# A Mamba stage on one Trainium2 core: table loads in two blocks, decays five states ahead, two additions moved to ScalarE

## The chip, the cores and the metric

The kernel runs on one core of one Trainium2 chip. The metric is the device time of one execution in microseconds (us). The core has five engines that each work through their own queue in order and wait for each other on semaphores: TensorE (PE in the profile, with its weight loads as PEld), VectorE (DVE), ScalarE (ACT), GpSimd (POOL) and SyncE (SP), which only issues DMAs here.

## The reference, cut to what matters

The model is a small vision tower: token embedding, linear attention, a mixture of experts, a bidirectional Mamba layer, a quantised MLP, two more attention layers and two more mixtures of experts, on 16 items of 129 tokens and 192 features. The change touches the Mamba layer alone. For each direction it computes, with inner width 384 and 16 states:

```
u, z = split(x @ in_w.T)                      # 384 wide each
uc = silu(conv_b + sum_k pad(u)[k:k+L] * conv_w[:, k])        # 4 taps
dt, B, C = split(uc @ xproj_w.T, [12, 16, 16])
dt = softplus(dt @ dt_w.T + dt_b);  A = -exp(A_log)
h_n = exp(dt * A_n) * h_n(previous token) + dt * uc * B_n     # per state n
y = sum_n h_n * C_n + uc * D_skip
out = (y * silu(z)) @ out_w.T
```

## The kernel before

The stage `mamba` works through 16 passes t (8 tiles of two items forward, then 8 backward). In a pass the 384 channels lie as three chunks of 128 partitions by 258 tokens, so a whole array is 128 x 774. Each pass runs over 16 states n; s = 16 t + n counts the states through. For one state the work goes round the engines:

- TensorE, `broadcast(s)`: one matmul spreads B_n over the partitions into the one bank `b_ps`. It waits until VectorE has read the bank for the state before.
- VectorE, `inject(s)`: dtu times `b_ps` into `inject_ps` (two buffers). `scan(s)`: the recurrence over the tokens, from `decay` and `inject_ps` into `state`. Its order is inject(s+1), scan(s); at n = 2 it also gates the pass before (`gate`).
- ScalarE, `decays(s)`: three Exp activations, one per chunk, into one of DECAY_BUFS buffers, issued DECAY_LEAD states ahead.
- GpSimd: state times C_n into `seen`; TensorE, `add_seen`: two matmuls with the identity add `seen` up in `y_ps`, SUM_LAG = 3 states later.

Into this loop other passes' work is laid in pieces, one a state, by a list written out by hand, `SLOTS`: u, conv, xd and dt of pass t+2, z of pass t+1, out of pass t-1. TensorE computes a piece into `work_ps`, one bank; ScalarE copies it out. TensorE's piece w waits until ScalarE has read every piece before it (`work_read`). TensorE's order in a state is broadcast(s+2), add_seen(s-3), at n = 2 `add_skip` (six matmuls that wait for `gate`), then the piece. ScalarE's order is decays, one step of the softplus for pass t+1, the reading of the piece, and at n = 6 (`TABLES_AT`) a block: Ln for pass t+1, then Silu of `uc` (pass t+2) and of `sz` (pass t). Exp, Ln and Silu each need a table load on ScalarE. The softplus is max(x, 0) + log1p(exp(-|x|)), the last as a short series for small arguments and as Ln for large ones; GpSimd adds the parts (`series`, `add_high`, `step_size`, `step_input`) behind states 5, 7, 8 and 9. Before the first pass the same pieces run one after the other (START for pass 0, AFTER for pass 1).

Of the kernel before, what the change touches and what calls it, by code (L numbers as in the profile page):

```python
# [15 lines left out]
ALU = mybir.AluOpType  # L16
# [1456 lines left out]
MT = MG * N  # L1473
# [5 lines left out]
DECAY_BUFS = 5  # L1479
PARTS_BUFS = 3  # L1480
DECAY_LEAD = 3
# [14 lines left out]
def mamba(nc, dram, xn, mout, weights, ident, sel, loaded, count):  # L1496
# [42 lines left out]
    def back(t):  # L1539
        return t >= MTILES  # L1540

    square_scale, square_bias, square_rest = log1p_series()
    with Stage(nc, "mamba") as st:
# [37 lines left out]
        with st.block() as block:  # L1581
# [17 lines left out]
            def _(pool):  # L1599
# [38 lines left out]
                def step_size(t):  # L1638
                    pool.wait_ge(sem["own_step"], 4 * t + 4)
# [12 lines left out]
                pool.wait_ge(sem["log_ready"], 3)  # L1652
                series(0)
                add_high(0)
                step_size(0)
                step_input(0)
# [115 lines left out]
            def _(act):  # L1772
# [106 lines left out]
                square(0)  # L1879
                logarithm(0)  # L1880
# [7 lines left out]
                for t in range(PASSES):  # L1888
                    for n in range(STATES):
# [26 lines left out]
            def _(dve):  # L1916
# [46 lines left out]

                inject(0)
# [1171 lines left out]
```

## Time and profile before

| | us |
|---|---|
| median of 3 runs | 2825.51 |
| lowest and highest of them | 2824.55, 2836.91 |
| the profiled execution | 2828.78 |
| its span, first to last instruction | 2827.0 |
| stage `mamba`: first matmul, first scan, last scan, last gate (start) | 683.57, 750.99, 1509.9, 1515.2 |
| busy over the whole span: PE, DVE, ACT, POOL | 2253.8, 1444.2, 1032.0, 1135.3 |

The profile is of one execution. The Mamba stage is 832 us of its span, so a pass takes some 48 us of the time; the other stages are not touched by the change. A row of a timeline gives the start, the duration, the engine, the line, the operation and its operands, and in brackets how long the engine had been idle before it and what released it.

### The profile page before, as it was taken

The page shows a single profiled execution, that of the slowest core. Times are in us where ns is not written, and L with a number is a line of the kernel's source. Part 1 is how long each engine was busy: PE and PEld are TensorE (multiplying, and loading weights), DVE is VectorE, ACT ScalarE, POOL GpSimd, SP SyncE. Part 2 cuts the span into 40 slices and gives each one's busy share as a digit, 9 for nine tenths or more (in the row PEclk, how much of TensorE's full clock was granted, in tenths as well). Part 3 has the DMA queues.
Part 4 walks back from the last instruction along what each step waited for, and adds up shares of the span by engine and source line. Part 5 has one row for each costly group of instructions (what it writes and reads, how often), then busy time and mean ns, then how long its engine had stood idle before and what let it go on. Part 6 is the DMA issues. An engine that isn't in the chain of part 4 may idle for free. (4 is left out here: it accounts for less than half of the span.)

```text
span 2827.0 us, 32378 instructions
## 1 busy us (share of the span) xinstructions
PE 2253.8 (80%) x10192; PEld 1556.5 (55%) x10192; DVE 1444.2 (51%) x2290; ACT 1032.0 (37%) x2329; POOL 1135.3 (40%) x903
## 2 busy tenths in 40 slices
PE   6889553976688888888876559969996999945996
PEld 4545422754455555555544328845574767734775
DVE  1344431435289898989896544541144236531222
ACT  2300211321577777777763233321121113311210
POOL 0100045543398888888884100004033235323111
PEclk9788566985699999999997557959897879957998
DMA  9000212332011111111110000031022000051112
GB/s 239 21 1 0 74 50 74 111 112 80 31 46 46 46 46 46 46 46 46 46 46 1 23 10 1 1 78 46 18 65 77 1 0 1 2 153 57 34 34 74
DMA packets 91184, 136.37 MB, mean 48 GB/s; under 512 B 12809, under 2 KB 80537, under 8 KB 86102
## 3 DMA queue, kind: packets, MB, share of 16 engines
q1 hardware_dynamic: 76950, 108.90, 14.1%
q0 software_dynamic: 14080, 25.53, 2.7%
q8 instruction: 84, 1.38, 0.2%
q14 instruction: 70, 0.57, 0.1%
HBM read 91.14 MB, written 46.28 MB: 49 GB/s over the span
## 5 line engine op out<-in xcount | busy, mean ns | idle before, releaser
L1666 POOL TENSOR_TENSOR mamba_seen<-mamba_state,mamba_c_all 128x774 f32<-128x774 f32 x256 | 440.8, 1738 | 106.2 <-DVE mamba_state L1953 102.6
L1953 DVE TENSOR_TENSOR_SCAN mamba_state<-mamba_decay,mamba_inject_ps 128x774 f32<-128x774 f32 x256 | 450.2, 1759 | 20.0 <-ACT mamba_decay L1867 20.0
L1741 PE MATMUL mamba_y_ps<-mamba_seen,bimamba_ident 128*128 128x387 f32 x1024 | 376.3, 490 | 4.1 <-POOL mamba_seen L1666 3.9
L1867 ACT ACTIVATE mamba_decay<-mamba_dt,mamba_A 128x256 f32<-128x256 f32 x768 | 329.6, 499 | 8.2 <-DVE mamba_state L1953 7.8
L1939 DVE TENSOR_TENSOR mamba_inject_ps<-mamba_dtu,mamba_b_ps 128x774 f32<-128x774 f32 x256 | 248.0, 969 | 108.0 <-PE mamba_b_ps L1727 62.0
L1741 PEld LDWEIGHTS mamba_y_ps<-mamba_seen,bimamba_ident 128*128 128x128 f32 x1024 | 176.5, 192 | 94.9 <-POOL mamba_seen L1666 7.2
L2586 POOL TENSOR_TENSOR collab_keys<-collab_k_all,collab_mixing 108x1548 f32<-108x1548 f32 (+1 forms) x32 | 89.8, 2826 | 139.7 <-issue 82.3
L1302 DVE COPY geluexp_mlp_turned<-geluexp_mlp_turned_ps 128x768 f32<-128x768 f32 x40 | 38.3, 958 | 175.4 <-PE geluexp_mlp_turned_ps L1226 175.4
L1184 POOL DMA_INDIRECT geluexp_z<-geluexp_mlp_sent_rows,geluexp_mlp_rows x40 | 38.9, 972 | 189.8 <-DVE geluexp_mlp_sent_rows L1310 184.2
L1217 PE MATMUL geluexp_mlp_hid_ps<-geluexp_up,geluexp_mlp_xt 96*128 x320 | 112.3, 494 | 0.2 <-issue 0.2
L1184 POOL DMA_INDIRECT grouped_z<-grouped_mlp_sent_rows,grouped_mlp_rows x80 | 77.8, 972 | 79.6 <-DVE grouped_mlp_sent_rows L1310 56.8
L962 POOL DMA_INDIRECT grouped_xs<-grouped_x_tok,grouped_pos x68 | 65.9, 969 | 94.3 <-issue 94.0
L1184 POOL DMA_INDIRECT shared_z<-shared_mlp_sent_rows,shared_mlp_rows x40 | 38.9, 972 | 153.0 <-DVE shared_mlp_sent_rows L1310 150.9
L1702 PE MATMUL mamba_work_ps<-mamba_upad,mamba_diag 128*128 128x258 f32 x384 | 97.4, 398 | 3.2 <-ACT mamba_uc L1795 1.7
L1727 PE MATMUL mamba_b_ps<-mamba_parts,bimamba_sel 128*128 128x258 bf16 x256 | 71.8, 281 | 32.9 <-DVE mamba_inject_ps L1939 32.8
L2843 PE MATMUL collab_s_ps<-collab_keys,collab_q_all 108*128 108x387 f32 (+1 forms) x256 | 96.1, 499 | 0.8 <-PEq L67 0.8
L1217 PE MATMUL grouped_mlp_hid_ps<-grouped_up,grouped_mlp_xt 96*128 (+1 forms) x320 | 90.2, 405 | 7.5 <-DVE grouped_mlp_hid L1296 4.8
L1296 DVE TENSOR_TENSOR grouped_mlp_hid<-grouped_mlp_hid_ps,grouped_mlp_s 128x128 f32<-128x128 f32 x80 | 23.3, 292 | 141.2 <-ACT grouped_mlp_s L1280 132.8
L1284 ACT ACTIVATE geluexp_mlp_hid<-geluexp_mlp_hid_ps 128x768 f32<-128x768 f32 x40 | 32.4, 811 | 168.1 <-PE geluexp_mlp_hid_ps L1217 168.1
L1697 PE MATMUL mamba_work_ps<-xn,bimamba_in_w_f 96*128 96x258 f32 x192 | 61.0, 446 | 40.4 <-ACT bimamba_mout L1820 16.1
L1702 PEld LDWEIGHTS mamba_work_ps<-mamba_upad,mamba_diag 128*128 128x128 f32 x384 | 75.1, 197 | 28.1 <-ACT mamba_uc L1795 3.6
L1235 PE MATMUL geluexp_mlp_y_ps<-geluexp_down,geluexp_mlp_turned 128*128 x480 | 84.8, 327 | 0.8 <-DVE geluexp_mlp_sent_rows L1310 0.7
(653 smaller groups left out, 4810.6 us busy)
## 6 DMA issues: line engine op xcount, KB each, us to landing
mamba_c_all<-mamba_c SPq DMA_DIRECT2D x32, 1032.0 KB, 5.5
grouped_xs<-embed_empty SPq DMA_DIRECT2D x1, 7760.0 KB, 36.3
grouped_mlp_rows<-grouped_xs SPq DMA_DIRECT2D x20, 388.0 KB, 3.4
grouped_x_tok<-grouped_z SPq DMA_DIRECT2D x16, 384.0 KB, 6.4
geluexp_up<-in_geluexp_up SPq DMA_DIRECT2D x1, 4608.0 KB, 25.6
geluexp_down<-in_geluexp_down SPq DMA_DIRECT2D x1, 4608.0 KB, 36.1
shared_xs<-embed_empty SPq DMA_DIRECT2D x1, 3880.0 KB, 52.4
geluexp_xs<-embed_empty SPq DMA_DIRECT2D x1, 3880.0 KB, 39.9
```

The source lines that it names most:

```text
L1184: pool.indirect_dma_start(out=z, out_offset=bass.IndirectOffsetOnAxis(ap=rows[:, q % 3, b % FETCH, D:D + 1].bitcast(mybir.dt.uint32), axis=0),
L1217: mm = pe.matmul(hid_ps[:, b % 2, a, 0:part], xt[0:r, b % 2, j, :], up[0:r, j, ds(e * W + a * part, part)], start=(j == 0), stop=(j == 1))
L1235: mm = pe.matmul(y_ps[:, 0:D], turned[:, b % 2, u, :], down[:, ds(e * (U * D) + u * D, D)], start=(u == 0), stop=(u == U - 1))
L1666: pool.tensor_tensor(seen[:, s % SEEN_BUFS].rearrange("p (c n) -> p c n", c=IC), state[:, s % STATE_BUFS].rearrange("p (c n) -> p c n", c=IC),
L1702: mm = pe.matmul(out.rearrange("p (b n) -> p b n", b=MG), diag[:, back(t), c, k, :], upad[:, c, :, shift:shift + N], start=(k == 0), stop= ...
L1727: pe.matmul(b_ps[:, 0:MT], sel[:, n, :], parts[:, t % PARTS_BUFS, :], start=True, stop=True).then_inc(sem["b_done"], 1)
L1741: mm = pe.matmul(y_ps[:, i, 0:PART], ident[:], seen[:, s % SEEN_BUFS, i * PART:(i + 1) * PART], start=False, stop=(n == STATES - 1))
L1867: ins = act.activation(decay[:, buf, c, :, a:b], by_item(dt[:, t % 2])[:, c, :, a:b], ACT.Exp, scale=A[:, back(t), c, n:n + 1])
L1939: dve.tensor_tensor(by_item(inject_ps[:, s % 2, 0:FLAT]), by_item(dtu[:, t % 2]), b_ps[:, 0:MT].rearrange("p (b n) -> p b n", b=MG).unsque ...
L1953: dve.tensor_tensor_scan(flat[0], flat[1], flat[2], 0.0, ALU.mult, ALU.add).then_inc(sem["scanned"], 1)
L2586: pool.tensor_tensor(keys[0:R[j], b % 2, j], k_all[0:R[j], j, item(b)].unsqueeze(1).broadcast_to([R[j], H, N]), mixing[0:R[j], j, :].unsqu ...
L2843: mm = pe.matmul(s_ps[:, i, 0:PER * N], q_all[0:R[j], j, patches(b)], keys[0:R[j], b % 2, j, i * PER:(i + 1) * PER, :].rearrange("p h n -> ...
```

## The change

Five things change in `mamba`:

1. The order of the pieces: z moves from slots 9 to 11 to slots 4, 6 and 8, between the convs; out moves from slots 4 and 7 to 10 and 12; the empty slot moves from 8 to 9.
2. ScalarE's block at n = 6 becomes two: Ln at n = 5, both Silus at n = 7, each with Exp work of `decays` behind it.
3. Decays run five states ahead in seven buffers, not three ahead in five.
4. The softplus's two additions of a constant go from GpSimd to ScalarE, as Identity activations with a bias, one behind Square and one behind Ln. For pass 0 what is left of GpSimd's chain goes to VectorE.
5. On TensorE the piece of n = 2 goes ahead of `add_skip`, and the pieces of START use `work_ps` and `b_ps` in turn, so that a piece waits for the read of the piece two before it.

```diff
-DECAY_BUFS = 5
+DECAY_BUFS = 7
-DECAY_LEAD = 3
+DECAY_LEAD = 5
...
-    SLOTS = [("u", 0), ("u", 1), ("u", 2), ("conv", 0), ("out", 0), ("conv", 1), ("conv", 2), ("out", 1),
-             None, ("z", 0), ("z", 1), ("z", 2), ("xd", 0), ("dt", 0), ("dt", 1), ("dt", 2)]
+    SLOTS = [("u", 0), ("u", 1), ("u", 2), ("conv", 0), ("z", 0), ("conv", 1), ("z", 1), ("conv", 2),
+             ("z", 2), None, ("out", 0), ("xd", 0), ("out", 1), ("dt", 0), ("dt", 1), ("dt", 2)]
-    TABLES_AT = 6
+    LOG_AT = 5
+    SILU_AT = 7
...
+        def bank(w):
+
+            return b_ps if w < len(START) and w % 2 else work_ps
...
                 def series(t):
-                    pool.wait_ge(sem["soft_step"], 6 * t + 5)
-                    pool.tensor_scalar(poly[:], poly[:], square_rest, None, ALU.add).then_inc(sem["own_step"], 1)
-                    pool.wait_ge(sem["own_step"], 4 * t + 1)
+                    pool.wait_ge(sem["soft_step"], 8 * t + 6)
                     pool.tensor_tensor(poly[:], poly[:], low[:], ALU.mult).then_inc(sem["own_step"], 1)
 
                 def add_high(t):
-                    pool.wait_ge(sem["soft_step"], 6 * t + 6)
-                    pool.tensor_scalar(high[:], high[:], minus_log, None, ALU.add).then_inc(sem["own_step"], 1)
-                    pool.wait_ge(sem["own_step"], 4 * t + 3)
+                    pool.wait_ge(sem["soft_step"], 8 * t + 8)
                     pool.tensor_tensor(relu[:], relu[:], high[:], ALU.add).then_inc(sem["own_step"], 1)
...
                     w = number[kind, t, c]
-                    if w:
+                    if w > len(START):
                         pe.wait_ge(sem["work_read"], w)
+                    elif w >= 2:
+                        pe.wait_ge(sem["work_read"], w - 1)
...
+                        if piece_at(t, n):
+                            piece(*piece_at(t, n))
                         if n == SUM_LAG - 1:
                             add_skip(t)
-                        if piece_at(t, n):
-                            piece(*piece_at(t, n))
...
                     act.activation(poly[:], low[:], ACT.Square, bias=series_bias, scale=square_scale).then_inc(
                         sem["soft_step"], 1)
+                    act.wait_ge(sem["soft_step"], 8 * t + 5)
+                    act.activation(poly[:], poly[:], ACT.Identity, bias=series_rest).then_inc(sem["soft_step"], 1)
...
                     act.activation(high[:], high[:], ACT.Ln, bias=one).then_inc(sem["soft_step"], 1)
+                    act.wait_ge(sem["soft_step"], 8 * t + 7)
+                    act.activation(high[:], high[:], ACT.Identity, bias=minus_log).then_inc(sem["soft_step"], 1)
...
-                        if n == TABLES_AT:
-                            if t < LAST:
-                                logarithm(t + 1)
+                        if n == LOG_AT and t < LAST:
+                            logarithm(t + 1)
+                        if n == SILU_AT:
                             if t + 2 <= LAST:
                                 silu_u(t + 2)
                             silu_z(t)
```

ScalarE before, in pass 1 from the decays issued at n = 6 on. `mamba_uc` at L1795 is the reading of conv 2, `mamba_high` the Ln, `mamba_uc` and `mamba_sz` at L1848 and L1852 the two Silus, `mamba_mout` the reading of out 1.

```order
L1867 ACTIVATE mamba_decay<-mamba_dt,mamba_A 128x2x128 x3
L1795 ACTIVATE mamba_uc<-mamba_work_ps,bimamba_cols_f 128x258
L1844 ACT_TABLE_LOAD
L1844 ACTIVATE mamba_high<-mamba_high,mamba_consts 128x774
L1848 ACT_TABLE_LOAD
L1848 ACTIVATE mamba_uc<-mamba_uc 128x774
L1852 ACTIVATE mamba_sz<-mamba_sz 128x774
L1867 ACT_TABLE_LOAD
L1867 ACTIVATE mamba_decay<-mamba_dt,mamba_A 128x2x128 x3
L1820 ACTIVATE bimamba_mout<-mamba_work_ps 96x258
```

The same place of the change, from the decays issued at n = 5 on; `mamba_uc` at L1798 is the reading of conv 1 and then of conv 2, `mamba_sz` at L1820 the reading of z 1, L1851 the new Identity.

```order
L1874 ACTIVATE mamba_decay<-mamba_dt,mamba_A 128x2x128 x3
L1798 ACTIVATE mamba_uc<-mamba_work_ps,bimamba_cols_f 128x258
L1849 ACT_TABLE_LOAD
L1849 ACTIVATE mamba_high<-mamba_high,mamba_consts 128x774
L1851 ACTIVATE mamba_high<-mamba_high,mamba_consts 128x774
L1874 ACT_TABLE_LOAD
L1874 ACTIVATE mamba_decay<-mamba_dt,mamba_A 128x2x128 x3
L1820 ACTIVATE mamba_sz<-mamba_work_ps 128x258
L1874 ACTIVATE mamba_decay<-mamba_dt,mamba_A 128x2x128 x3
L1798 ACTIVATE mamba_uc<-mamba_work_ps,bimamba_cols_f 128x258
L1855 ACT_TABLE_LOAD
L1855 ACTIVATE mamba_uc<-mamba_uc 128x774
```

Between the reading of a conv and that of the next piece there were three table loads, three activations and one state's decays; now, between conv 1 and z 1, there are two loads, the Ln, the Identity and one state's decays, and a second block begins behind conv 2. The change has 15 table loads more on ScalarE in all (86 for 71).

TensorE before, in pass 1, from conv 2 (n = 6) to z 0 (n = 9); `mamba_b_ps` is the broadcast, `mamba_y_ps` add_seen, L1715 and L1717 the piece out 1, L1697 z 0.

```order
L1702 MATMUL mamba_work_ps<-mamba_upad,mamba_diag 128x258 x4
L1727 MATMUL mamba_b_ps<-mamba_parts,bimamba_sel 128x258
L1741 MATMUL mamba_y_ps<-mamba_seen,bimamba_ident 128x387 x2
L1715 MATMUL mamba_work_ps<-mamba_gated,bimamba_out_w_f 96x258 x3
L1717 MATMUL mamba_work_ps<-xn,bimamba_ident 96x258
L1727 MATMUL mamba_b_ps<-mamba_parts,bimamba_sel 128x258
L1741 MATMUL mamba_y_ps<-mamba_seen,bimamba_ident 128x387 x2
L1727 MATMUL mamba_b_ps<-mamba_parts,bimamba_sel 128x258
L1741 MATMUL mamba_y_ps<-mamba_seen,bimamba_ident 128x387 x2
L1697 MATMUL mamba_work_ps<-xn,bimamba_in_w_f 128x258 x2
```

The same engine of the change, from z 0 (n = 4, L1698) over conv 1 (L1703) and z 1 to conv 2 (n = 7).

```order
L1698 MATMUL mamba_work_ps<-xn,bimamba_in_w_f 128x258 x2
L1730 MATMUL mamba_b_ps<-mamba_parts,bimamba_sel 128x258
L1744 MATMUL mamba_y_ps<-mamba_seen,bimamba_ident 128x387 x2
L1703 MATMUL mamba_work_ps<-mamba_upad,mamba_diag 128x258 x4
L1730 MATMUL mamba_b_ps<-mamba_parts,bimamba_sel 128x258
L1744 MATMUL mamba_y_ps<-mamba_seen,bimamba_ident 128x387 x2
L1698 MATMUL mamba_work_ps<-xn,bimamba_in_w_f 128x258 x2
L1730 MATMUL mamba_b_ps<-mamba_parts,bimamba_sel 128x258
L1744 MATMUL mamba_y_ps<-mamba_seen,bimamba_ident 128x387 x2
L1703 MATMUL mamba_work_ps<-mamba_upad,mamba_diag 128x258 x4
```

Before, the piece that waits for ScalarE's block is z 0, with the empty slot ahead of it; now conv 2 waits for the reading of z 1, which stands behind ScalarE's first block, and the broadcast of the next state stands behind conv 2.

VectorE of the change, ahead of its first inject (before, nothing stood there; the four operations and two additions were GpSimd's).

```order
L1973 TENSOR_TENSOR mamba_poly<-mamba_poly,mamba_low 128x774
L1975 TENSOR_TENSOR mamba_relu<-mamba_relu,mamba_high 128x774
L1977 TENSOR_TENSOR mamba_dt<-mamba_poly,mamba_relu 128x774
L1980 TENSOR_TENSOR mamba_dtu<-mamba_dt,mamba_uc 128x774
L1947 TENSOR_TENSOR mamba_inject_ps<-mamba_dtu,mamba_b_ps 128x774 x2
```

The four operations are the softplus's and dtu's of pass 0.

## Rows read from the trace of the kernel before

**Rows 1.** Waits of VectorE, 751 to 1512 us: in total, times, longest.

```profile
DVE mamba_inject_ps L1939 <- PE mamba_b_ps L1727: 62.0, 84, 15.5
DVE mamba_state L1953 <- ACT mamba_decay L1867: 20.0, 14, 1.6
```

**Rows 2.** Timeline of VectorE: start, duration, instruction, [idle before <-releaser].

```profile
1150.53 0.97 DVE L1939 TENSOR_TENSOR mamba_inject_ps<-mamba_dtu,mamba_b_ps 128x774 f32<-128x774 f32 x1 [0.21 <-PE mamba_b_ps L1727]
...
1163.16 0.97 DVE L1939 TENSOR_TENSOR mamba_inject_ps<-mamba_dtu,mamba_b_ps 128x774 f32<-128x774 f32 x1 [0.52 <-PE mamba_b_ps L1727]
...
1171.38 1.77 DVE L1953 TENSOR_TENSOR_SCAN mamba_state<-mamba_decay,mamba_inject_ps 128x774 f32<-128x774 f32 x1 [1.42 <-ACT mamba_decay L1867]
...
1186.59 0.97 DVE L1939 TENSOR_TENSOR mamba_inject_ps<-mamba_dtu,mamba_b_ps 128x774 f32<-128x774 f32 x1
...
1189.27 0.97 DVE L1939 TENSOR_TENSOR mamba_inject_ps<-mamba_dtu,mamba_b_ps 128x774 f32<-128x774 f32 x1
...
1198.31 0.97 DVE L1939 TENSOR_TENSOR mamba_inject_ps<-mamba_dtu,mamba_b_ps 128x774 f32<-128x774 f32 x1 [0.21 <-PE mamba_b_ps L1727]
```

**Rows 3.** Timeline of TensorE, pass t = 8.

```profile
1161.04 1.91 PE L1702 MATMUL mamba_work_ps<-mamba_upad,mamba_diag 128*128 128x258 f32 x8
...
1162.79 0.27 PE L1727 MATMUL mamba_b_ps<-mamba_parts,bimamba_sel 128*128 128x258 bf16 x1
...
1162.89 1.47 PE L1741 MATMUL mamba_y_ps<-mamba_seen,bimamba_ident 128*128 128x387 f32 x4
...
1164.20 1.47 PE L1715 MATMUL mamba_work_ps<-mamba_gated,bimamba_out_w_f 128*96 128x258 f32 x6
...
1167.47 1.47 PE L1741 MATMUL mamba_y_ps<-mamba_seen,bimamba_ident 128*128 128x387 f32 x4
...
1171.61 1.14 PE L1697 MATMUL mamba_work_ps<-xn,bimamba_in_w_b 96*128 96x258 f32 x4 [2.67 <-ACT bimamba_mout L1820]
```

**Rows 4.** Timeline of ScalarE, same pass; the last row is of the next.

```profile
1163.05 0.48 ACT L1795 ACTIVATE mamba_uc<-mamba_work_ps,bimamba_cols_b 128x258 f32<-128x258 f32 x1 [1.49 <-PE mamba_work_ps L1702]
...
1163.54 1.28 ACT L1844 ACT_TABLE_LOAD   x1
...
1164.83 0.94 ACT L1844 ACTIVATE mamba_high<-mamba_high,mamba_consts 128x774 f32<-128x774 f32 x1
...
1165.79 1.28 ACT L1848 ACT_TABLE_LOAD   x1
...
1168.69 1.28 ACT L1867 ACT_TABLE_LOAD   x1
...
1169.99 1.30 ACT L1867 ACTIVATE mamba_decay<-mamba_dt,mamba_A 128x256 f32<-128x256 f32 x3
...
1171.20 0.36 ACT L1820 ACTIVATE bimamba_mout<-mamba_work_ps 96x258 f32<-96x258 f32 x1
...
1191.60 0.93 ACT L1827 ACTIVATE mamba_high<-mamba_poly,mamba_consts 128x774 f32<-128x774 f32 x1
```

**Rows 5.** Timeline of TensorE, first pass (t = 0).

```profile
790.93 1.31 PE L1697 MATMUL mamba_work_ps<-xn,bimamba_in_w_f 96*128 96x258 f32 x4 [2.61 <-ACT mamba_sz L1817]
...
794.83 1.22 PE L1697 MATMUL mamba_work_ps<-xn,bimamba_in_w_f 96*128 96x258 f32 x4
```

**Rows 6.** Busy time by stretch; the last three columns are PEclk, DMA share, GB/s.

```profile
791.80:795.10 3.30, 3.30 (x8) 1.83 (x6) 3.27 (x3) 1.85 (x5) 3.30 (x3) 0.50 0.00 0
810.00:1508.00 698.00, 611.73 (x2390) 377.83 (x2389) 636.97 (x488) 531.22 (x1118) 594.08 (x373) 1.00 0.14 45
```

**Rows 7.** Timeline of GpSimd and VectorE at the stage's start.

```profile
685.50 3.34 POOL L1607 MEMSET mamba_decay<- 128x3870 f32 x1
...
731.82 1.82 POOL L1649 TENSOR_TENSOR mamba_dtu<-mamba_dt,mamba_uc 128x774 f32<-128x774 f32 x1
...
750.11 0.97 DVE L1939 TENSOR_TENSOR mamba_inject_ps<-mamba_dtu,mamba_b_ps 128x774 f32<-128x774 f32 x1 [15.46 <-PE mamba_b_ps L1727]
```

**Rows 8.** Costliest groups on the page: TensorE's sum over the states.

```profile
L1741 PE MATMUL mamba_y_ps<-mamba_seen,bimamba_ident 128*128 128x387 f32 x1024 | 376.3, 490 | 4.1 <-POOL mamba_seen L1666 3.9
```

More of the change, by code:

```diff
@@ L1626, in series @@
                 def series(t):
-                    pool.wait_ge(sem["soft_step"], 6 * t + 5)
-                    pool.tensor_scalar(poly[:], poly[:], square_rest, None, ALU.add).then_inc(sem["own_step"], 1)
-                    pool.wait_ge(sem["own_step"], 4 * t + 1)
+                    pool.wait_ge(sem["soft_step"], 8 * t + 6)
                     pool.tensor_tensor(poly[:], poly[:], low[:], ALU.mult).then_inc(sem["own_step"], 1)
                 def add_high(t):
-                    pool.wait_ge(sem["soft_step"], 6 * t + 6)
-                    pool.tensor_scalar(high[:], high[:], minus_log, None, ALU.add).then_inc(sem["own_step"], 1)
-                    pool.wait_ge(sem["own_step"], 4 * t + 3)
+                    pool.wait_ge(sem["soft_step"], 8 * t + 8)
                     pool.tensor_tensor(relu[:], relu[:], high[:], ALU.add).then_inc(sem["own_step"], 1)
                 def step_size(t):
-                    pool.wait_ge(sem["own_step"], 4 * t + 4)
+                    pool.wait_ge(sem["own_step"], 2 * t + 2)
                     if t >= 2:
@@ L1651, in _ @@
                 residue(0)
[L1652 to L1656, printed above, removed]
                 residue(1)
@@ L1689, in piece @@
                     w = number[kind, t, c]
-                    if w:
+                    if w > len(START):
                         pe.wait_ge(sem["work_read"], w)
+                    elif w >= 2:
+                        pe.wait_ge(sem["work_read"], w - 1)
+                    if w < len(START) and kind in ("conv", "dt"):
+                        source = ("u", t, c) if kind == "conv" else ("xd", t, 0)
+                        pe.wait_ge(sem["work_read"], number[source] + 1)
                     side = weights[back(t)]
-                    out = work_ps[:, 0:MT]
+                    out = bank(w)[:, 0:MT]
                     if kind in ("u", "z"):
@@ L1724, in broadcast @@
                         pe.wait_ge(sem["parts_ready"], t + 1)
+                    if s == 0:
+                        pe.wait_ge(sem["work_read"], len(START))
                     if s:
@@ L1783, in piece @@
                     w = number[kind, t, c]
-                    src = work_ps[:, 0:MT]
+                    src = bank(w)[:, 0:MT]
                     cols = weights[back(t)]["cols"]
@@ L1829, in exponent_low @@
                 def exponent_low(t):
-                    act.wait_ge(sem["soft_step"], 6 * t + 1)
+                    act.wait_ge(sem["soft_step"], 8 * t + 1)
                     act.activation(low[:], low[:], ACT.Exp, bias=minus_edge, scale=-1.0).then_inc(sem["soft_step"], 1)
                 def exponent_high(t):
-                    act.wait_ge(sem["soft_step"], 6 * t + 2)
+                    act.wait_ge(sem["soft_step"], 8 * t + 2)
                     act.activation(high[:], high[:], ACT.Exp, bias=minus_edge).then_inc(sem["soft_step"], 1)
                 def square(t):
-                    act.wait_ge(sem["soft_step"], 6 * t + 3)
+                    act.wait_ge(sem["soft_step"], 8 * t + 3)
                     act.activation(poly[:], low[:], ACT.Square, bias=series_bias, scale=square_scale).then_inc(
                         sem["soft_step"], 1)
+                    act.wait_ge(sem["soft_step"], 8 * t + 5)
+                    act.activation(poly[:], poly[:], ACT.Identity, bias=series_rest).then_inc(sem["soft_step"], 1)
                 def logarithm(t):
-                    act.wait_ge(sem["soft_step"], 6 * t + 4)
+                    act.wait_ge(sem["soft_step"], 8 * t + 4)
                     act.activation(high[:], high[:], ACT.Ln, bias=one).then_inc(sem["soft_step"], 1)
+                    act.wait_ge(sem["soft_step"], 8 * t + 7)
+                    act.activation(high[:], high[:], ACT.Identity, bias=minus_log).then_inc(sem["soft_step"], 1)
                 def silu_u(t):
@@ L1879, in _ @@
                 square(0)
+                act.wait_ge(sem["log_ready"], 3)
                 logarithm(0)
@@ L1962, in gate @@
                                       ALU.mult).then_inc(sem["gated_ready"], 1)
+                dve.wait_ge(sem["soft_step"], 6)
+                dve.tensor_tensor(poly[:], poly[:], low[:], ALU.mult).then_inc(sem["own_step"], 1)
+                dve.wait_ge(sem["soft_step"], 8)
+                dve.tensor_tensor(relu[:], relu[:], high[:], ALU.add).then_inc(sem["own_step"], 1)
+                dve.wait_ge(sem["own_step"], 2)
+                dve.tensor_tensor(dt[:, 0], poly[:], relu[:], ALU.add).then_inc(sem["dt_ready"], 1)
+                dve.wait_ge(sem["dt_ready"], 1)
+                dve.wait_ge(sem["uc_ready"], 1)
+                dve.tensor_tensor(dtu[:, 0], dt[:, 0], uc[:, 0], ALU.mult).then_inc(sem["dtu_ready"], 1)
                 inject(0)
```

## The prediction

> **What bounds the kernel now.** The page's chain of what ended last covers only the last experts, far behind the change, so I read the Mamba stage from VectorE's waits, then its timeline over one pass, then TensorE's and ScalarE's timelines at the places where VectorE waits. From one inject to the next VectorE needs 2.68 us when nothing holds it (1186.59 to 1189.27), while a full pass lasts 1198.31 - 1150.53 = 47.78 us [rows 2]. Its idle time in that pass is 0.21 + 5 x 0.52 waiting for the broadcast (four rows read like the one at 1163.16) and 1.42 waiting for a decay: 4.23 us. Without it the pass would take 43.55. So VectorE is the bound, and a change can win 4.23 us a pass. Passes 1 to 13 carry every kind of piece, 13 x 4.23 = 55 of the 82 us of waits in the stage [rows 1]; the start (15.46 in one wait [rows 7]) and the first pass have most of the rest. Each wait has its reason in the rows. The 0.52: TensorE's state with a conv takes 0.10 for the broadcast, 1.31 for add_seen, 1.75 for the conv (1161.04 to 1162.79 to 1162.89 to 1164.20 [rows 3]), 3.16 in all, against 2.68; an out piece is four matmuls as well. The 1.42: ScalarE's block from the first load to the next decays is 1169.99 - 1163.54 = 6.45 us [rows 4], more than three states of lead cover.
>
> **The change part by part.** I count from R, the moment at which ScalarE starts to read a conv. The conv started 2.01 before (1161.04, 1163.05), the broadcast behind it at R - 0.26, and VectorE's inject on that at R + 0.11 [rows 2 to 4].
>
> *Order of pieces and add_skip.* The light z (two matmuls, 0.87) now stands between heavy convs: conv and z together take 3.16 + 2.28 = 5.44 for two states, against 5.36. TensorE keeps pace, and the waits of 0.52 at u, conv and out before n = 8 go, about 2.8 us a pass. u ahead of add_skip fills a wait for the gate.
>
> *Lead of five.* VectorE has four states in hand when ScalarE's block starts, 10.7 us, so the 1.42 goes too. All 4.23 are then gone, if nothing else is late. What is late next is the reading of the pieces, since both blocks now stand between two of them.
>
> *First block.* From R, on ScalarE: reading of conv 1 up to the load 0.49, load 1.29, Ln 0.96 (start to next load), Identity 0.96 (no row shows it on 774 columns; taken as Relu with a bias, 0.93 [rows 4], plus 0.03 for its wait on the Ln; bounds 0.48, the same form over a third of the columns, and 1.29, a load), load 1.30, decays 1.21: z 1 is read from R + 6.21 to R + 6.60, and TensorE goes on 0.05 later (1171.20 + 0.36, then 1171.61 [rows 3, 4]), at R + 6.65. What stands there on TensorE is conv 2, and behind it the broadcast. TensorE had finished add_seen at R - 0.26 + 2 x 1.41 + 0.87 = R + 3.43: idle 3.22 us. Conv 2 ends at R + 8.40, and inject starts 0.37 later at R + 8.77. VectorE wanted it two states after R + 0.11, at R + 5.47. A stall of 3.30 us.
>
> *Square's Identity at n = 4.* Between reading conv 0 and z 0 ScalarE has 0.37 + 1.21 + 0.96 + 0.85, so TensorE may start conv 1 at 3.83 after that R; it was ready at 3.43, and its broadcast lets VectorE go at 3.83 + 1.75 + 0.37 = 5.95, wanted at 5.47 or, if VectorE was a little behind, later: 0 to 0.48, I take 0.28.
>
> *Second block.* With T the inject after the stall, conv 2 is read from T - 0.11. Then 0.49, then 2.90 for load and two Silus (1165.79 to 1168.69), 1.30, 1.21: z 2 is read at T + 5.79 to 6.18, out 0 starts at T + 6.23, and its broadcast lets VectorE go at 6.23 + 1.75 + 0.37 = T + 8.35, wanted three states after T, T + 8.04: 0.31. The empty slot at n = 9 hides the rest. Then xd (2.72) costs 0.04 and out 1 (3.16) 0.48.
>
> The pass now waits 0.28 + 3.30 + 0.31 + 0.04 + 0.48 = 4.41 instead of 4.23: +0.2 us, and 0.18 rounded, 13 x 0.2 = **+2.6**. What was won by order and lead comes back in one wait, because `work_ps` is one bank and conv 2 may not start until z 1 is read. The bounds of Identity alone make the stall 2.82 to 3.63, 13 x (-0.3 to +0.5) = -4 to +7 in all.
>
> *Table loads.* A load takes 1.28 and the activation follows 1.29 after the load's start; between an activation's end and the next there are 1.31 [rows 4], and that is in the sum. The Trainium skill (ScalarE: Activation LUTs, section "What ACT_TABLE_LOAD costs") adds a drain of about 1.38 us to the 1.28 of each load; two loads in the first block would by that make the stall 2.7 us longer, and the sum 36 us larger. The rows show no such drain: Ln ends at 1165.77 and its load starts at 1165.79.
>
> *GpSimd's two additions.* They leave GpSimd, and TensorE waited for GpSimd's `seen` 3.9 us in the whole kernel [rows 8]: 0 to -3.9, I take 0. Their price on ScalarE is in the blocks. dtu for the next pass is not awaited in either order.
>
> *Start.* GpSimd clears seven decay buffers, not five: 3.34 x 7/5, +1.3 ahead of ScalarE's first read. Two Identities +1.9, two more states of decays 2 x 1.21 = +2.4. On the other side nine handovers of one bank (from conv end to TensorE's next start some 0.8 us: R - 0.26 to R + 0.54) can be saved, 0 to -7.2. GpSimd's dtu ends at 733.64, the first scan waits until 750.11 + 0.88 for the broadcast behind the z pieces [rows 7]: VectorE's faster sum there is covered by ScalarE's and TensorE's pieces and wins nothing. So -1.6 to +5.6; I take **+1**. The first pass has no out pieces and loses about as much as before, 0 within 1.
>
> *The clock.* In the first pass TensorE stood idle for 2.61 us, and the clock granted right after was 0.50, the 1.2 GHz level [rows 5, 6]; z, broadcast and add_seen then took 794.83 - 790.93 = 3.90 instead of 0.87 + 0.10 + 1.31 = 2.28, a loss of 1.6 us. In the 13 passes behind it the idle time is 2.67 each and the clock stayed at 1.00, 2.4 GHz, to the end of the stage [rows 3, 6]. So a gap of 2.6 to 2.7 us, then work close together, lies where the clock falls once in 14. The change makes the gap 3.22, and behind it stands conv 2 for which VectorE already waits, so that a loss is paid in full. Bounds: none of 14, 0, and all, 14 x 1.6 = 22.4. I take half, **+11.2**.
>
> Sum: 2.6 + 1 + 11.2 = **+15 us**. The profiled execution took 2828.78 us, 2827.0 of span and 1.8 around it; with the change 2843.6. It lies 3.3 above the median of 2825.51, so I predict a median of **2841 us**. A measurement can tell some 0.5% (14 us) from no change, so this is barely slower.
>
> **The rivals.**
> A, *the clock holds*: idle time rises by only 0.55 us and no gap falls. Then the sum is 2.6 + 1: 2829 us, the same. For it speaks that 13 of 14 gaps held; against it that the 14th, the shortest, did not.
> B, *each gap falls*: 2.6 + 1 + 22.4, 2852 us. The Trainium skill (TensorE: Matmul & The Clock Gate, section "Why this matters for your kernels") advises against idle gaps between bursts of matmuls, because the engine drops to the lower rate; the trace agrees at one gap of 14.
> C, *faster*: the first block is a load shorter. If the Exp behind Ln cost no reload (1.30), the stall would be 2.0, the idle gap 1.92, below all that lost the clock, and a pass would wait 3.1: 13 x -1.1 + 1 = -13.6, 2812 us, at the edge of what can be told. It decides from there on: each further 0.1 us off the chain from conv 1's read to z 1's wins 1.3 us, and with the chain 3.3 shorter the time would be 2786. The Trainium skill (ScalarE: Activation LUTs, section "Table sets: the hidden batching unit") lists one set that holds both exp and ln. Against it, the order of the change shows a load between the Identity and the decays, and none of the rows has Exp directly behind Ln.
> D, *dearer blocks*: a load and its wait cost more than the rows give, 2.7 a pass as above, and all gaps fall: 2852 + 36 = 2888.
>
> **How the numbers follow.** The forecast, with a part of the gaps falling (3 to 11, 2834 to 2846), 0.50; A 0.22; B 0.16; C 0.08; D 0.02; the start lands 5 us or more to either side, 0.02. The forecast lies over 2839.6, the bound of slower, where seven gaps or more fall, some 0.6 of its cases. Slower by over 0.5%: 0.30 + 0.16 + 0.02 + 0.01 = 0.49; faster, under 2811.4: most of C, 0.06; same: the rest, 0.45. The range reaches from below A to above B with the Identity's bounds and leaves out C and D: 2822 to 2859.
>
> **What would show it.** In the profile after, VectorE's waits for a decay vanish; its waits for the broadcast are few and one in each pass is about 3.3 us, behind conv 2; TensorE's conv 2 waits some 3.2 us for ScalarE's `sz`; a pass lasts 47.9 us where the clock holds, 1 to 2 us more where it falls; table loads rise by 15. I am wrong if the long wait is under 2 us (then faster), if the granted clock is 1.00 through the stage (A), or if the loads behind Ln take longer than 1.3 us.

## The result and the profile after

The changed kernel took 2856.51 us (median of 5 runs, 2852.19 to 2858.18) against 2825.51 before. The two medians lie 31 us apart; the ratio on record for these runs is 1.0085, 95% interval 1.006 to 1.011, which is 24 us, between 17 and 31. So it is slower, and how much within these bounds stays open. Its profiled execution took 2858.18 us, with a span of 2856.5.

To see where it went I cut the stage at the first matmul, the first scan, the gates in pass 1 and in pass 14 (thirteen full passes lie between), and the start of the last two scans. In us:

| | before | after | difference |
|---|---|---|---|
| first matmul to first scan | 67.4 | 70.6 | +3.2 |
| first scan to the first gate | 61.4 | 65.3 | +3.9 |
| the thirteen full passes | 621.1 | 643.1 | +22.0 |
| from there to the last two scans | 74.8 | 74.8 | 0 |

The stage is 29.1 us longer, and the spans differ by 29.5. Both hold single executions: what lies ahead of the stage, which the change does not touch, was 5.6 longer in this one, and what lies behind it 5.2 shorter, so a few us in any row but that of the passes can be chance. VectorE's waits in the stage after, in total, times and longest, answer to [rows 1]:

```profile
DVE mamba_inject_ps L1947 <- PE mamba_b_ps L1730: 122.0, 59, 29.3
```

No row names a decay any more, while the waits for the broadcast became fewer and twice as long in sum (without the longest one on each side, which stands ahead of the first scan, 46.5 and 92.7 us). VectorE's timeline over two full passes, with the first and the last gate of the thirteen (start, duration, instruction, idle time before it and its releaser), answers to [rows 2]:

```profile
824.98 0.97 DVE L1968 TENSOR_TENSOR mamba_gated<-mamba_y_ps,mamba_sz 128x774 f32<-128x774 f32 x1
...
1183.81 0.97 DVE L1947 TENSOR_TENSOR mamba_inject_ps<-mamba_dtu,mamba_b_ps 128x774 f32<-128x774 f32 x1 [0.38 <-PE mamba_b_ps L1730]
...
1194.23 0.97 DVE L1947 TENSOR_TENSOR mamba_inject_ps<-mamba_dtu,mamba_b_ps 128x774 f32<-128x774 f32 x1 [5.12 <-PE mamba_b_ps L1730]
...
1233.71 0.97 DVE L1947 TENSOR_TENSOR mamba_inject_ps<-mamba_dtu,mamba_b_ps 128x774 f32<-128x774 f32 x1 [0.39 <-PE mamba_b_ps L1730]
...
1242.46 0.97 DVE L1947 TENSOR_TENSOR mamba_inject_ps<-mamba_dtu,mamba_b_ps 128x774 f32<-128x774 f32 x1 [3.44 <-PE mamba_b_ps L1730]
...
1250.86 0.97 DVE L1947 TENSOR_TENSOR mamba_inject_ps<-mamba_dtu,mamba_b_ps 128x774 f32<-128x774 f32 x1 [0.42 <-PE mamba_b_ps L1730]
...
1256.74 0.97 DVE L1947 TENSOR_TENSOR mamba_inject_ps<-mamba_dtu,mamba_b_ps 128x774 f32<-128x774 f32 x1 [0.52 <-PE mamba_b_ps L1730]
...
1282.04 0.97 DVE L1947 TENSOR_TENSOR mamba_inject_ps<-mamba_dtu,mamba_b_ps 128x774 f32<-128x774 f32 x1 [0.38 <-PE mamba_b_ps L1730]
...
1468.12 0.97 DVE L1968 TENSOR_TENSOR mamba_gated<-mamba_y_ps,mamba_sz 128x774 f32<-128x774 f32 x1
```

Two passes that do the same work differ: 1233.71 - 1183.81 = 49.90 us, with a wait of 5.12 in it, and 1282.04 - 1233.71 = 48.33, with 3.44. Of the thirteen passes one alone has the 3.44; twelve have 4.08 to 5.34 in its place. TensorE's timeline in the same two passes answers to [rows 3]; the conv at line 1703 is conv 2:

```profile
1190.34 3.58 PE L1703 MATMUL mamba_work_ps<-mamba_upad,mamba_diag 128*128 128x258 f32 x8 [3.04 <-ACT mamba_sz L1820]
1193.70 0.42 PE L1730 MATMUL mamba_b_ps<-mamba_parts,bimamba_sel 128*128 128x258 bf16 x1
...
1240.24 2.01 PE L1703 MATMUL mamba_work_ps<-mamba_upad,mamba_diag 128*128 128x258 f32 x8 [3.04 <-ACT mamba_sz L1820]
1242.08 0.27 PE L1730 MATMUL mamba_b_ps<-mamba_parts,bimamba_sel 128*128 128x258 bf16 x1
```

In both, conv 2 waits 3.04 us for ScalarE's reading of z 1. It then takes 3.58 us in the one and 2.01 in the other, and the broadcast that VectorE waits for stands behind it. The granted clock of these stretches (third column from the end) answers to [rows 6]:

```profile
1190.70:1194.00 3.30, 3.30 (x10) 2.46 (x9) 0.00 (x0) 0.78 (x2) 2.87 (x2) 0.50 0.62 220
1241.90:1245.20 3.30, 3.30 (x15) 2.16 (x14) 2.70 (x3) 2.83 (x4) 1.58 (x1) 1.00 0.32 135
810.00:1508.00 698.00, 621.12 (x2333) 382.41 (x2334) 613.77 (x471) 566.23 (x1150) 523.55 (x341) 0.97 0.14 44
```

Behind the idle time the clock is 0.50 in the first pass, the 1.2 GHz level, and 1.00 in the second, 2.4 GHz. In twelve of the thirteen passes conv 2 takes 2.54 to 3.81 us instead of 2.01; below these are the passes in which the clock fell. ScalarE's timeline from the reading of conv 1 to that of z 1 answers to [rows 4]:

```profile
1183.69 0.47 ACT L1798 ACTIVATE mamba_uc<-mamba_work_ps,bimamba_cols_b 128x258 f32<-128x258 f32 x1 [0.97 <-PE mamba_work_ps L1703]
1184.18 1.28 ACT L1849 ACT_TABLE_LOAD   x1
1185.48 0.94 ACT L1849 ACTIVATE mamba_high<-mamba_high,mamba_consts 128x774 f32<-128x774 f32 x1
1186.45 0.94 ACT L1851 ACTIVATE mamba_high<-mamba_high,mamba_consts 128x774 f32<-128x774 f32 x1
1187.41 1.28 ACT L1874 ACT_TABLE_LOAD   x1
1188.71 1.31 ACT L1874 ACTIVATE mamba_decay<-mamba_dt,mamba_A 128x256 f32<-128x256 f32 x3
1189.92 0.36 ACT L1820 ACTIVATE mamba_sz<-mamba_work_ps 128x258 f32<-128x258 f32 x1
```

### The profile page after: what moved, and what is told of

Read it like the earlier page. It is cut to its first block and busy times, and to the rows that moved or that the text cites. A ratio compares the mean times of both kernels' runs of the same rounds, so it can differ in the third digit from the quotient of the medians.

```text
span 2856.5 us, 32401 instructions
## 1 busy us (share of the span) xinstructions
PE 2283.9 (80%) x10192; PEld 1574.0 (55%) x10192; DVE 1448.0 (51%) x2294; ACT 1079.4 (38%) x2378; POOL 1062.1 (37%) x867
## 5 line engine op out<-in xcount | busy, mean ns | idle before, releaser
L1703 PE MATMUL mamba_work_ps<-mamba_upad,mamba_diag 128*128 128x258 f32 x368 | 111.6, 455 | 46.8 <-ACT mamba_sz L1820 45.3
L1703 PEld LDWEIGHTS mamba_work_ps<-mamba_upad,mamba_diag 128*128 128x128 f32 x368 | 79.2, 223 | 83.0 <-ACT mamba_sz L1820 62.6
L1184 POOL DMA_INDIRECT grouped_z<-grouped_mlp_sent_rows,grouped_mlp_rows x80 | 77.8, 972 | 82.7 <-DVE grouped_mlp_sent_rows L1310 61.4
L1217 PEld LDWEIGHTS geluexp_mlp_hid_ps<-geluexp_up,geluexp_mlp_xt 96*128 96x128 f32 x320 | 60.5, 193 | 33.6 <-issue 2.4
```

What stands on the lines that cost most here:

```text
L1184: pool.indirect_dma_start(out=z, out_offset=bass.IndirectOffsetOnAxis(ap=rows[:, q % 3, b % FETCH, D:D + 1].bitcast(mybir.dt.uint32), axis=0),
L1217: mm = pe.matmul(hid_ps[:, b % 2, a, 0:part], xt[0:r, b % 2, j, :], up[0:r, j, ds(e * W + a * part, part)], start=(j == 0), stop=(j == 1))
L1703: mm = pe.matmul(out.rearrange("p (b n) -> p b n", b=MG), diag[:, back(t), c, k, :], upad[:, c, :, shift:shift + N], start=(k == 0), stop= ...
```

## The experiments

The theory: with one bank, conv 2 has to wait until ScalarE, behind load, Ln, Identity, load and decays, has read z 1, and the clock that falls behind TensorE's idle time makes the stall longer. The rivals: ScalarE simply has too much work (more loads, two Identities a pass); or the clock is the whole loss. Runs of the kernel before, taken with each group, stand behind each ratio; in the first four they had a median of 2833.19, in the last four of 2828.73, against 2825.51 above. So runs are compared by their ratios. The times that runs 1 to 4 were expected to take count from 2856 for the changed kernel.

**1. The piece read ahead of the decays.** The same instructions, with two readings (z 1 at n = 6, z 2 at n = 8) in another place of ScalarE's queue:

```diff
+                        early = n in (LOG_AT + 1, SILU_AT + 1)
+                        if early and piece_at(t, n):
+                            piece(*piece_at(t, n))
                         if s + DECAY_LEAD < PASSES * STATES:
                             decays(s + DECAY_LEAD)
...
-                        if piece_at(t, n):
+                        if not early and piece_at(t, n):
                             piece(*piece_at(t, n))
```

> The changed kernel with one thing moved: at n = 6 and n = 8 ScalarE reads the piece out of the bank before it computes the decays of that state, not after; the work of every engine is the same. If the cost is the single bank (conv 2 on TensorE waits 3.0 us for the reading of z 1, which stands on ScalarE behind a load, Ln, Identity, another load and the decays), then z 1 is read some 2.5 us earlier (load 1.30 and decays 1.2 no longer ahead of it), the long wait of VectorE falls from 3.4 to 5.3 us to under 1.2, the granted clock falls in 5 or fewer of the 13 full passes, and the time is 2800 to 2830 us. If ScalarE simply has too much to do (47 us more than before), the order of its queue changes nothing and the time stays at 2850 to 2860.

2815.26 us, a ratio of 0.9939 (0.9914 to 0.9965): 0.6% faster than before, and inside the expected 2800 to 2830. On ScalarE z 1 is read ahead of the load, TensorE's conv 2 waits 0.42, and VectorE 0.83 (timelines of this kernel, ScalarE, TensorE, then VectorE from gate to gate):

```profile
1195.47 0.48 ACT L1798 ACTIVATE mamba_uc<-mamba_work_ps,bimamba_cols_b 128x258 f32<-128x258 f32 x1 [0.97 <-PE mamba_work_ps L1703]
...
1199.09 0.37 ACT L1820 ACTIVATE mamba_sz<-mamba_work_ps 128x258 f32<-128x258 f32 x1
1199.47 1.28 ACT L1874 ACT_TABLE_LOAD   x1
...
1199.51 2.01 PE L1703 MATMUL mamba_work_ps<-mamba_upad,mamba_diag 128*128 128x258 f32 x8 [0.42 <-ACT mamba_sz L1820]
...
1183.68 0.97 DVE L1971 TENSOR_TENSOR mamba_gated<-mamba_y_ps,mamba_sz 128x774 f32<-128x774 f32 x1
...
1201.73 0.97 DVE L1950 TENSOR_TENSOR mamba_inject_ps<-mamba_dtu,mamba_b_ps 128x774 f32<-128x774 f32 x1 [0.83 <-PE mamba_b_ps L1730]
...
1230.48 0.97 DVE L1971 TENSOR_TENSOR mamba_gated<-mamba_y_ps,mamba_sz 128x774 f32<-128x774 f32 x1
```

A pass lasts 1230.48 - 1183.68 = 46.80 us, all thirteen alike, with the clock at 1.00. The place of the reading in the queue was the cost; ScalarE's amount of work, which did not change, was not.

**2. TensorE kept busy ahead of conv 2.** The twelve added matmuls write unused columns; the result does not use them.

```diff
+                        if n == SILU_AT and piece_at(t, n):
+                            for _ in range(FILL):
+                                pe.matmul(y_ps[:, 1, PART:PART + 125], ident[:], ident[:, 0:125], start=False,
+                                          stop=False, skip_group_check=True)
```

> The changed kernel with work added on TensorE alone: ahead of the piece of n = 7 (conv 2) twelve matmuls of 125 columns, about 2.5 us, whose results go into unused columns of y_ps; they fill most of the idle time ahead of conv 2 and nothing waits for them. If the clock falls because TensorE stands idle there, and this costs the 1.3 us a pass by which the stall is above 3.44, the clock is granted in full through the full passes (3 falls or fewer), every stall behind conv 2 is 3.4 to 3.6 us, and the time is 2856 - 15 = 2841 (2836 to 2846). If the falls have another cause, or the stall is long for another reason, it stays at 2853 to 2862. If the clock were the whole loss, it would be 2828.

2839.41 us, a ratio of 1.0009 (0.9982 to 1.0037). VectorE's timeline, with the first and the last gate of the thirteen passes:

```profile
810.24 0.97 DVE L1973 TENSOR_TENSOR mamba_gated<-mamba_y_ps,mamba_sz 128x774 f32<-128x774 f32 x1
...
1169.27 0.97 DVE L1952 TENSOR_TENSOR mamba_inject_ps<-mamba_dtu,mamba_b_ps 128x774 f32<-128x774 f32 x1 [3.45 <-PE mamba_b_ps L1731]
...
1438.61 0.97 DVE L1973 TENSOR_TENSOR mamba_gated<-mamba_y_ps,mamba_sz 128x774 f32<-128x774 f32 x1
```

The busy time and granted clock of the long stretch:

```profile
810.00:1508.00 698.00, 643.01 (x2674) 410.01 (x2672) 628.47 (x483) 568.74 (x1151) 530.76 (x342) 1.00 0.14 43
```

The stall is 3.44 or 3.45 in all thirteen passes, and these take 1438.61 - 810.24 = 628.4 us instead of 643.1: the clock's part of the loss in the passes is 14.7 us. By the ratios the run is 21 us under the changed kernel, more than the 15 expected, and no longer told from the kernel before. So the time does not refute the rival that the clock is the whole loss, but the trace does: the 3.44 remains in every pass, and the thirteen take 7.3 us more than the 621.1 before. In the two profiles another 6 us stand ahead of the first scan, 64.6 here and 70.6 there, with the same code and the same waits; the granted clock of that stretch was 0.66 and 0.57. Whether these are the other 6 of the times is not shown, since each profile is of one execution.

**3. The additions back on GpSimd.** For pass 0 too, where VectorE's four operations go back with them (not in the cut):

```diff
-                    act.activation(poly[:], poly[:], ACT.Identity, bias=series_rest).then_inc(sem["soft_step"], 1)
...
-                    act.activation(high[:], high[:], ACT.Identity, bias=minus_log).then_inc(sem["soft_step"], 1)
...
+                    pool.tensor_scalar(poly[:], poly[:], square_rest, None, ALU.add).then_inc(sem["own_step"], 1)
...
+                    pool.tensor_scalar(high[:], high[:], minus_log, None, ALU.add).then_inc(sem["own_step"], 1)
```

> The changed kernel with the softplus's two additions back on GpSimd (pass 0's too, with the chain of VectorE ahead of the first scan back on GpSimd); order of pieces, blocks and lead stay changed. The first block is an Identity (0.96) shorter and n = 4 too. By the bank's wait the stall is 3.44 - 0.96 = 2.5 us, the wait behind conv 1 goes, so -1.4 a pass where the clock falls as before, 13 x 1.4 = 18, 2838; and where the gap of 2.1 us on TensorE no longer makes the clock fall, 15 more, 2823. GpSimd has 2.2 us twice a pass more; if that were a cost of its own (its seen late for TensorE), TensorE's waits for seen rise by more than 4 us and the time stays at 2850 or above. If ScalarE's total work is the bound, the 28 us of Identities come off it: 2828.

2827.6 us, a ratio of 0.9974 (0.9946 to 1.0001): faster than the changed kernel, not told from the one before. TensorE's conv 2 in two passes, and VectorE's inject behind each:

```profile
1110.96 3.63 PE L1712 MATMUL mamba_work_ps<-mamba_upad,mamba_diag 128*128 128x258 f32 x8 [2.07 <-ACT mamba_sz L1829]
...
1159.48 2.01 PE L1712 MATMUL mamba_work_ps<-mamba_upad,mamba_diag 128*128 128x258 f32 x8 [2.07 <-ACT mamba_sz L1829]
...
1114.87 0.97 DVE L1952 TENSOR_TENSOR mamba_inject_ps<-mamba_dtu,mamba_b_ps 128x774 f32<-128x774 f32 x1 [4.05 <-PE mamba_b_ps L1739]
...
1161.71 0.97 DVE L1952 TENSOR_TENSOR mamba_inject_ps<-mamba_dtu,mamba_b_ps 128x774 f32<-128x774 f32 x1 [2.36 <-PE mamba_b_ps L1739]
```

Conv 2 waits 2.07 instead of 3.04, 0.97 less, the price of one Identity in the block. Where the clock holds, a pass is 46.90, 1.43 shorter, as expected; the clock still fell in 6 of 13, though the idle time was only 2.07. GpSimd's additions cost nothing that shows: in the stage TensorE waited 1.5 us for `seen`. By its time alone the run does not separate the bank (2823 to 2838 expected) from ScalarE's load (2828); run 1 does.

**4. One block.**

```diff
-    LOG_AT = 5
+    LOG_AT = 7
```

> The changed kernel with Ln at n = 7 together with the Silus, so that a pass has one block and 15 table loads fewer; order, lead and additions as changed. If table loads (or ScalarE's total work) are the cost, 15 x 1.3 = 20 us come off: 2836. If it is the bank's wait behind a block, the one block now stands between the readings of conv 2 and z 2 and is 0.49 + 1.29 + 0.96 + 0.96 + 2.9 + 1.3 + 1.2 = 9.1 us long, out 0 waits for it over the states at n = 8 to 10, and VectorE's longest wait is 5 us or more: 2865 to 2890, with the clock falling in most passes.

2869.24 us, a ratio of 1.0129 (1.0066 to 1.0192), inside the expected 2865 to 2890. Its interval overlaps that of the changed kernel (1.006 to 1.011), so the times do not say which of the two is slower. The traces do for the passes: with fifteen loads fewer the thirteen take 1472.55 - 809.47 = 663.1 us instead of 643.1. The loads in themselves are not the cost. The first and the last gate, and between them out 0 on TensorE and VectorE behind it:

```profile
809.47 0.97 DVE L1968 TENSOR_TENSOR mamba_gated<-mamba_y_ps,mamba_sz 128x774 f32<-128x774 f32 x1 [0.18 <-PE mamba_y_ps L1744]
...
1192.15 2.90 PE L1716 MATMUL mamba_work_ps<-mamba_gated,bimamba_out_w_f 128*96 128x258 f32 x6 [4.14 <-ACT mamba_sz L1820]
...
1196.22 0.97 DVE L1947 TENSOR_TENSOR mamba_inject_ps<-mamba_dtu,mamba_b_ps 128x774 f32<-128x774 f32 x1 [5.52 <-PE mamba_b_ps L1730]
...
1472.55 0.97 DVE L1968 TENSOR_TENSOR mamba_gated<-mamba_y_ps,mamba_sz 128x774 f32<-128x774 f32 x1
```

**5. Reading first in four places.** As run 1, with

```diff
+    EARLY = (6, 8, 10, 12)
```

> As the first run of these experiments (the piece read ahead of the decays at n = 6 and 8), and also at n = 10 and 12, where out 0 and out 1 are read; no engine's work changes. In that run the pass still waits 0.39 + 0.83 + 0.67 + 0.92 + 0.53. If these are waits for the bank too, the 0.92 and 0.53 behind out 0 and out 1 shrink by the decays that the reading no longer waits for, so that a pass is about 1 us shorter than 46.80: 13 x 1 = 13 us off its time, a ratio to the kernel before of 0.988 to 0.991. If TensorE's own work for two heavy states is the bound there, the pass stays at 46.8 and the ratio at 0.994.

2802.78 us, a ratio of 0.9912 (0.9880 to 0.9945), at the edge of the expected 0.988 to 0.991. In run 1 xd on TensorE had waited for the reading of out 0, and VectorE for the broadcast behind xd:

```profile
1212.14 1.57 PE L1708 MATMUL mamba_work_ps<-mamba_uc,bimamba_x_w_b 128*128 128x258 f32 x6 [1.32 <-ACT bimamba_mout L1823]
...
1213.93 0.97 DVE L1950 TENSOR_TENSOR mamba_inject_ps<-mamba_dtu,mamba_b_ps 128x774 f32<-128x774 f32 x1 [0.91 <-PE mamba_b_ps L1730]
```

VectorE's timeline in this run, from out 1 of one pass to out 1 of the next:

```profile
1160.62 0.97 DVE L1951 TENSOR_TENSOR mamba_inject_ps<-mamba_dtu,mamba_b_ps 128x774 f32<-128x774 f32 x1 [0.39 <-PE mamba_b_ps L1731]
...
1206.41 0.97 DVE L1951 TENSOR_TENSOR mamba_inject_ps<-mamba_dtu,mamba_b_ps 128x774 f32<-128x774 f32 x1 [0.38 <-PE mamba_b_ps L1731]
```

A pass is 45.79 us, 1.01 under run 1; the 0.92 is gone and the 0.53 behind out 1 is 0.39. So the 0.92 was the bank too. The 0.39 that stays at out 1 is near the 0.48 by which TensorE's heavy state, 3.16 us, is longer than VectorE's; that it is TensorE's own work is not shown.

**6. Both together**: `EARLY` as in run 5 and the additions as in run 3.

> The changed kernel with both: the piece read ahead of the decays at n = 6, 8, 10 and 12, and the two additions back on GpSimd (pass 0's too). By the bank's wait the two add up: without the Identity of n = 4 the 0.39 goes, without that behind Ln the chain of conv 1's read to z 1's is 0.96 shorter and the 0.83 goes; what stays is about 0.8 us of the 4.23 that a pass waited before. A pass of 44.2 to 44.8 against 47.78 before and 46.80 with the reads moved alone: 13 x 3.2 = 42 us under the kernel before, a ratio of 0.982 to 0.986. If GpSimd's additions cost anything (its seen late for TensorE), a pass stays above 45.5 and the ratio above 0.988.

2786.62 us, a ratio of 0.9839 (0.9812 to 0.9866): the fastest of all, some 45 us under the kernel before. VectorE's timeline, where some 0.49 and 0.38 are all that most passes still wait:

```profile
1154.94 0.97 DVE L1956 TENSOR_TENSOR mamba_inject_ps<-mamba_dtu,mamba_b_ps 128x774 f32<-128x774 f32 x1 [0.47 <-PE mamba_b_ps L1740]
...
1188.24 0.97 DVE L1956 TENSOR_TENSOR mamba_inject_ps<-mamba_dtu,mamba_b_ps 128x774 f32<-128x774 f32 x1 [0.38 <-PE mamba_b_ps L1740]
...
1199.38 0.97 DVE L1956 TENSOR_TENSOR mamba_inject_ps<-mamba_dtu,mamba_b_ps 128x774 f32<-128x774 f32 x1 [0.49 <-PE mamba_b_ps L1740]
```

A pass lasts 1199.38 - 1154.94 = 44.44 us, against the 43.55 that VectorE needs by itself.

**7. The lead of three in the changed kernel.**

```diff
-DECAY_BUFS = 7
+DECAY_BUFS = 5
-DECAY_LEAD = 5
+DECAY_LEAD = 3
```

> The changed kernel with decays three states ahead in five buffers, as before; the rest stays changed. By the durations on ScalarE a block is now at most 0.49 + 1.29 + 0.96 + 0.96 + 1.30 = 5.0 us long, under two states, so that a lead of three covers it: VectorE's waits for decays stay under 1 us in the whole stage, and the time is that of the changed kernel or some us less (two states of decays fewer ahead of the first scan), a ratio of 1.003 to 1.010. If the lead of five is what took the 1.42 us away, the waits for decays come back, about 1.4 us a pass, and the ratio rises to 1.013 or more.

2846.01 us, a ratio of 1.0058 (1.0044 to 1.0071). VectorE's waits have no row for a decay here either:

```profile
DVE mamba_inject_ps L1947 <- PE mamba_b_ps L1730: 112.3, 59, 22.4
```

With two short blocks the lead of five is not needed. Its ratio does not lie clear of the changed kernel's, and its clock fell in 11 of the 13 passes, behind a gap of 3.04 us as there. From first matmul to first scan it takes 61.2 us, 3.5 less than run 2 with its lead of five, at nearly the same clock (0.67 and 0.66).

**8. The lead of five in the kernel before**: the same two constants, the other way round.

> The kernel before with one part of the change alone: decays five states ahead in seven buffers. If the wait of 1.42 us for decays is simply won, 13 x 1.4 = 18 us: a ratio of 0.993 to 0.995. If it comes back as a wait for the bank (out 1 on TensorE may not start until conv 2, and the empty slot's broadcast not be followed by z 0 until out 1 is read behind the block of load, Ln, load, two Silus, load), VectorE waits for the broadcast there instead, a pass lasts 47.4 to 47.8 where the clock holds, and TensorE idles longer ahead of it, so that the clock falls in some passes: a ratio of 0.999 to 1.008.

2850.71 us, a ratio of 1.0067 (1.0044 to 1.0090): this part alone makes the kernel before slower. TensorE's wait in the stretch of 810 to 1500 us (total, times, longest):

```profile
PE mamba_work_ps L1697 <- ACT bimamba_mout L1820: 34.8, 13, 2.7
```

The timeline of TensorE's z 0 in two passes, and of VectorE's waits in the same two:

```profile
1188.55 1.14 PE L1697 MATMUL mamba_work_ps<-xn,bimamba_in_w_b 96*128 96x258 f32 x4 [2.68 <-ACT bimamba_mout L1820]
...
1236.12 2.09 PE L1697 MATMUL mamba_work_ps<-xn,bimamba_in_w_b 96*128 96x258 f32 x4 [2.67 <-ACT bimamba_mout L1820]
...
1189.91 0.97 DVE L1939 TENSOR_TENSOR mamba_inject_ps<-mamba_dtu,mamba_b_ps 128x774 f32<-128x774 f32 x1 [1.34 <-PE mamba_b_ps L1727]
...
1238.52 0.97 DVE L1939 TENSOR_TENSOR mamba_inject_ps<-mamba_dtu,mamba_b_ps 128x774 f32<-128x774 f32 x1 [2.39 <-PE mamba_b_ps L1727]
...
1242.89 0.97 DVE L1939 TENSOR_TENSOR mamba_inject_ps<-mamba_dtu,mamba_b_ps 128x774 f32<-128x774 f32 x1 [1.73 <-PE mamba_b_ps L1727]
```

The 1.42 for a decay [rows 2] became 1.34 for the broadcast behind z 0: VectorE ran into the wait for the bank that had stood there all along, 2.67 us on TensorE [rows 3], and won 0.08. In 10 of 13 passes the clock fell as well, and the wait is 2.0 to 2.4, with a second one behind it; the thirteen passes take 638.4 us instead of 621.1.

## Why the prediction came out as it did

It said 2841 us, barely slower, with bounds of 2822 and 2859; 2856.51 lies near the upper one. It lies above the 2834 to 2846 of the forecast's own case, which had a chance of 0.50. The mechanism stood; the sizes were too small. Of the 14 us by which the stage grew in the profile beyond the forecast's 15, the pass has 4.6, the first pass 3.9, the clock 3.5 and the start 2.2.

- *Waits for decays vanish, and the gain comes back as one wait behind conv 2*: shown. ScalarE reads z 1 6.23 us after it starts on conv 1 (1183.69 to 1189.92), predicted 6.21. TensorE idles 3.04 (3.22), and VectorE waits 3.44 where the clock holds (3.30). Run 1 takes the wait away by the order of reading alone.
- *The pass, +0.2 us*: too small. Where the clock holds a pass waits 0.39 + 3.44 + 0.42 + 0.52 = 4.77, predicted 4.41; it lasts 48.33 against 47.78, so 13 x 0.55 = 7.2 us instead of 2.6. Each wait is 0.04 to 0.14 above its term.
- *The clock, half of 14 gaps, +11.2*: the count was the step that failed. The clock fell in 12 of 13 passes, so that rival B, all gaps, was nearer; each fall cost 14.7/12 = 1.2 us instead of 1.6. Run 2 shows the 14.7. A price too high and a count too low partly cancel, so that the 11.2 lies only 3.5 from the 14.7; that is luck. So is the nearness of B's 2852, which has 22.4 us for the clock. The price came from a stretch with z; here conv 2 stands behind the gap and took 0.5 to 1.8 us longer. The half was a choice between none and all that no row supported; the length of the gap, 3.22 us against 2.67, is no sure guide (runs 3 and 8, below). The advice behind B, that of the Trainium skill (TensorE: Matmul & The Clock Gate, "Why this matters for your kernels"), fits the changed kernel's trace better than my half.
- *The start, +1, and the first pass, 0*: +3.2 and +3.9 in the profile. The first pass has the stall of 3.44 too (796.01 on TensorE, after 3.04 us of idle time), which I had set off against its waits before; in run 1, without that stall, the first pass takes 61.8 against 61.4 before. The start is 64.6 in run 2 with the same code, 64.7 and 64.4 in runs 4 and 5 and 66.1 in run 1, all under the 67.4 before; so the +3.2 goes with the clock of this one execution. The lead of five costs 3.5 there (run 7 against run 2), predicted 1.3 + 2.4.
- *Identity at 0.96*: 1186.45 to 1187.41. *Loads at 1.30*: rival D did not occur. Ln starts 1.30 after its load (1184.18, 1185.48), the decays 1.30 after theirs (1187.41, 1188.71), and that load starts 0.02 after the Identity's end (1186.45 + 0.94).
- *GpSimd's additions worth nothing to the time there*: shown. TensorE's waits for `seen` went from 3.9 [rows 8] to 0.2, and putting the additions back (run 3) made the kernel faster.
- Rival A (the clock holds) and C (a load less in the first block) did not occur. Run 1 shortens the chain to z 1's reading by other means, from 6.23 to 1199.09 - 1195.47 = 3.62 us. By C's sum for 2.6 us this gives 2795 (2812, and 13 x 1.3 less); by its ratio it took 2808, and the waits that were left (0.83, 0.67, 0.92 in a pass) had taken over.

So of the five parts the additions lose time in this order of work (run 3 against the changed kernel, run 6 against run 5), the lead of five wins nothing (runs 7 and 8), and the new order with two blocks is part of a kernel 45 us faster than before once the piece is read ahead of the decays. The new order, the piece ahead of add_skip and the two banks of START were in no run by themselves. What that reading would do in the kernel before was not tried, nor a second bank for the pieces.

## What to carry to other kernels

Where one bank is handed back and forth between two engines, the reader's queue can set the pace, as it does here: put the reading ahead of any work that is needed only later, and ask for each block of table loads which reading stands behind it. A wait that ends last can hide another of almost the same size, so a deeper lead is worth only the difference between the two, here 0.08 of 1.42 us. When a change leaves TensorE idle for some us in each pass, give the clock's loss a price of its own and work out the time with all passes lost and with none: here, behind gaps of 2.07 to 4.14 us, the count was 0, 6, 10, 11, 12 and 13 of 13, and the rows of before could not tell which.

## What was not expected of the hardware

The length of TensorE's idle time did not by itself decide whether its granted clock fell. With 2.67 us in each of 13 passes it fell in none before [rows 3, 6], and in 10 of 13 in run 8, where VectorE came 0.2 us a pass sooner and the order of work on TensorE was the same. With 2.07 us it fell in 6 of 13 (run 3), with 3.04 in 12 of 13 in the changed kernel and 11 of 13 in run 7, with 4.14 in all 13 (run 4). What else decides stays open; no run here isolates it. Ahead of the first scan the same instructions with the same waits took 64.6 us in run 2 and 70.6 in the changed kernel's profile, at a granted clock of 0.66 and 0.57; so this start varied by 6 us with the clock, from one execution to another.
